# The last block's output product in two halves of the context, and weight splits placed one step later

**Trace summary.** How to read it: one execution, slowest core, us unless ns; L and a number is a source line. 1 busy time by engine, 2 the same in 40 slices (tenths; PEclk the granted TensorE clock), 3 DMA queues, 4 the chain that set the end, 5 groups by cost and what they waited for, 6 DMA issues and landing times.

```text
span 833.1 us, 16688 instructions
## 1 busy us (share of the span) xinstructions
PE 787.1 (94%) x5912; PEld 545.3 (65%) x5912; DVE 655.3 (79%) x1580; ACT 434.5 (52%) x918; POOL 233.5 (28%) x286
## 2 busy tenths in 40 slices
PE   4799999998998999998999999999999999999997
PEld 3579898897886889885655555555554555555545
DVE  5777877668767676776699998999999899999733
ACT  3341423313433332322277765777776677777884
POOL 0664755535344353422011111111010000100021
PEclk9999999998999999999999999999999999999999
DMA  9700000003021222652434331445553323211011
GB/s 313 249 0 2 0 2 0 1 1 121 1 66 62 76 76 77 168 150 74 114 78 89 78 77 30 99 102 123 108 117 70 76 53 66 55 28 26 5 25 51
DMA packets 65314, 60.60 MB, mean 73 GB/s; under 512 B 39889, under 2 KB 49873, under 8 KB 64145
## 3 DMA queue, kind: packets, MB, share of 16 engines
q1 hardware_dynamic: 65232, 59.55, 28.2%
HBM read 44.71 MB, written 18.74 MB: 76 GB/s over the span
## 4 chain that ended last, share of the span: by engine, by line
PE 46%; DVE 7%; issue 2%; ACT 2%; SPq 1%; POOL 1%; DMA 0%; ACTq 0%; DVEq 0%; POOLq 0%
PE bank L986 17%; PE bank L953 7%; PE pairB L953 4%; PE pairA L953 4%; DVE mxp L1409 3%; PE bank L964 3%; PE bank L588 3%; PE pairB L964 2%; PE pairA L964 2%; DVE junk L1415 1%; PE pairA L588 1%; PE pairB L588 1%; ACT pr L1142 1%; SPq L725 1%; SPq L759 1%
## 5 line engine op out<-in xcount | busy, mean ns | idle before, releaser
L1142 ACT ACTIVATE pr<-bank 128x512 f32<-128x512 f32 (+3 forms) x268 | 140.2, 549 | 53.0 <-PE bank L964 51.0
L986 PE MATMUL bank<-pr,vv 128*32 128x256 f32 (+1 forms) x2304 | 164.3, 373 | 2.1 <-ACT cxT L1152 2.1
L1569 POOL TENSOR_SCALAR_AFFINE_SELECT pr<-pr 128x256 f32<-128x256 f32 x128 | 50.6, 406 | 370.7 <-ACT pr L1142 370.3
L1142 ACT ACTIVATE pr<-pairB 128x512 f32<-128x512 f32 (+3 forms) x187 | 97.2, 538 | 35.3 <-PE pairB L964 31.4
L1409 DVE TENSOR_REDUCE mxp<-bank 128x1 f32<-128x512 f32 x162 | 108.5, 684 | 7.4 <-PE bank L953 7.0
L1142 ACT ACTIVATE pr<-pairA 128x512 f32<-128x512 f32 (+3 forms) x185 | 99.6, 551 | 23.7 <-PE pairA L964 20.4
L986 PEld LDWEIGHTS bank<-pr,vv 128*32 128x32 f32 x2304 | 65.7, 109 | 69.7 <-issue 30.9
L1409 DVE TENSOR_REDUCE mxp<-pairB 128x1 f32<-128x512 f32 x112 | 75.8, 683 | 2.8 <-PE pairB L953 2.6
L1409 DVE TENSOR_REDUCE mxp<-pairA 128x1 f32<-128x512 f32 x110 | 74.4, 683 | 0.7 <-PE pairA L953 0.7
L1415 DVE CUSTOM_DVE_ANT_0 junk<-bank,cmask 128x384 bf16<-128x384 f32 (+3 forms) x128 | 62.8, 506 | 9.9 <-PE bank L953 9.0
L1524 POOL TENSOR_TENSOR hT<-hr,hT 128x512 fp32r<-128x512 f32 x36 | 46.5, 1292 | 65.2 <-ACT hT L1062 65.2
(11 more groups left out here) (213 smaller groups left out, 1778.5 us busy)
## 6 DMA issues: line engine op xcount, KB each, us to landing
scr_k<-qks SPq DMA_DIRECT2D x24, 256.0 KB
qs_early<-scr_q SPq DMA_DIRECT2D x44, 126.0 KB
scr_q<-qks SPq DMA_DIRECT2D x18, 256.0 KB
ks_late<-scr_k SPq DMA_DIRECT2D x12, 384.0 KB
ks<-scr_k SPq DMA_DIRECT2D x8, 512.0 KB
ks_late<-scr_k SPq DMA_DIRECT2D x8, 512.0 KB
qs_early<-mall SPq DMA_DIRECT2D x176, 0.5 KB, 2.0
qs_late<-scr_q SPq DMA_DIRECT2D x20, 126.0 KB
```

What stands on the lines that cost most here:

```text
L986: mm = pe.matmul(bank[0][32 * c:32 * c + 32, lo - hf * 2 * P:2 * P], vv[:, kt, 2 * p + e, :], pr[:, g % 4, e, lo:(hf + 1) * 2 * P], start= ...
L1142: act.activation(pr[:, g % 4, e, off:], bank_of(step, e)[:, off:], ACT.Exp, scale=QK_SCALE)\
L1569: pool.affine_select(out=square, in_=square, compare_op=ALU.is_ge, fill=0.0, base=0, pattern=[[0, 2], [1, P]], channel_multiplier=-1).then ...
```

**Old kernel.**

| | before |
|---|---|
| median of 3 runs | 832.93 us (832.77 to 833.58) |
| profiled execution's own time | 835.29 us |
| its span | 833.1 us |
| granted TensorE clock, mean | 0.992 |
| TensorE (PE) busy | 787.1 us, 94% |
| VectorE (DVE) busy | 655.3 us, 79% |
| ScalarE (ACT) busy | 434.5 us, 52% |
| GpSimd (POOL) busy | 233.5 us, 28% |

**Task.**

```python
xn = _layernorm(x)
x = x + attn0(xn) + ffn0(xn)
xn = _layernorm(x)
x = x + attn1(xn) + ffn1(xn)

# attn1: 16 heads of 16
q = xn @ W_q.T
c_kv = xn @ W_dkv.T
k, v = c_kv @ W_uk.T, c_kv @ W_uv.T
scores = q @ k.T                       # per head, causal
ctx = softmax(scores / 4) @ v          # (2048, 256)
return ctx @ W_o_w.T + W_o_b
```

**Change tried.** In stage 1, the split of the third part of the gate and up weights moves behind the third projection and the first feed-forward tile, and the split of the layer-0 output weight behind the third feed-forward tile; GpSimd's first product waits for the split of the second part, not the third. The last block's combination weights are computed after its last feed-forward tile. In stage 2, for block 0, the scaling of the down weights moves behind feed-forward tile 2, and their low part behind tile 3. In stage 3, the last block's output product is done by halves of the context: `ga` transposes and splits one half of the context's columns for two tiles, `gb` multiplies the first half (heads 0 to 7), `gc` the second half into the same bank, and adds. The first half's `ga` steps stand ahead of the last products of the attention, and `gb` 0 and 1 ahead of the wait for the last normalising. The split context has four buffers in place of two.

```diff
 def stage1_plan():
-            ("proj", 1), ("wh", 2, 2), ("wh", 3, 2), ("w", 2, 2), ("w", 3, 2), ("proj", 2), ("ffn", 0, 0), ("ffn", 0, 1),
-            ("proj", 3), ("wh", 5), ("w", 5),
-            ("ffn", 0, 2), ("wp", 0), ("ffn", 0, 3), ("ls", 1), ("wp", 1), ...
+            ("proj", 1), ("wh", 2, 2), ("wh", 3, 2), ("proj", 2), ("ffn", 0, 0), ("w", 2, 2), ("w", 3, 2), ("ffn", 0, 1),
+            ("proj", 3),
+            ("ffn", 0, 2), ("wh", 5), ("w", 5), ("wp", 0), ("ffn", 0, 3), ("ls", 1), ("wp", 1), ...
...
-    plan += [("ffn", b, 3), ("comb", b), ("ffn", b, 4), ("kv", b), ...
-    plan += [..., ("ffn", b, 7), ("ffn", b, MS), ("oT", 0, 0), ("oT", 0, 1)]
+    plan += [("ffn", b, 3), ("ffn", b, 4), ("kv", b), ...
+    plan += [..., ("ffn", b, 7), ("ffn", b, MS), ("comb", b), ("oT", 0, 0), ("oT", 0, 1)]

 def stage2_plan():
-        plan += scaled + gated(b, 2) + high + [("k", b, 0), ("vs", b)] + lower + gated(b, 3) + nxt["oT"] + nxt["oT'"]
+        plan += gated(b, 2) + scaled + high + [("k", b, 0), ("vs", b)] + gated(b, 3) + lower + nxt["oT"] + nxt["oT'"]

 def stage3_plan():
-    main += products + [("cx", *steps[-1])] + [x for _, x in extras] + [("ct", *steps[-1])] + finish(final)
+    main += [("ga", 0, 0), ("ga", 0, 1)] + products + [("cx", *steps[-1])] + [x for _, x in extras] + [("ct", *steps[-1])]
+    main += [("gb", 0), ("gb", 1), ("ga", 1, 0), ("ga", 1, 1), ("gb", 2), ("gb", 3)] + [("gc", i) for i in range(TPB)]

-        fT = sb("fT", [P, 2, 2, KD, P], F32R, s23)
+        fT = sb("fT", [P, 4, 2, KD, P], F32R, s23)

 # TensorE
+                elif kind == "ga":
+                    _, k, half = step
+                    wait(pe, "cx_norm", ("ct", FINISH[-1], (k + 1) * PAIRS // KD - 1))
+                    wait_bank(pe, step)
+                    for t in range(2):
+                        mm = pe.transpose(bank_of(step)[:, tiles(t)], cx[:, CONTEXT[FINISH[-1]], 2 * half + t, tiles(k)], ident[:])
+                    mm.then_inc(S["end_turned"], 1)
+                elif kind in ("gb", "gc"):
+                    half, t = divmod(step[1], 2)
+                    k = int(kind == "gc")
+                    wait(pe, "end_lo", ("ga", k, half))
+                    if kind == "gb":
+                        wait_bank(pe, step)
+                    for n, (a, c) in enumerate(PASSES):
+                        mm = pe.matmul(bank_of(step)[:, 0:D], fT[:, 2 * (1 - k) + half, a, t, :], wo1[:, c, k, :],
+                                       start=kind == "gb" and n == 0, stop=kind == "gc" and n == len(PASSES) - 1)
+                    if kind == "gc":
+                        mm.then_inc(S["end_done"], 1)
 # ScalarE
+                elif kind == "ga":
+                    _, k, half = step
+                    wait(act, "end_turned", step)
+                    if k:
+                        wait(act, "fin_done", ("fb", FINISH[-2], 2 + half))
+                    act.activation(fT[:, 2 * (1 - k) + half, HI], bank_of(step)[:, 0:2 * P].rearrange("p (i t) -> p i t", i=2),
+                                   ACT.Copy).then_inc(S["end_hi"], 1)
 # VectorE
+                elif kind == "ga":
+                    _, k, half = step
+                    wait(dve, "end_hi", step)
+                    to = fT[:, 2 * (1 - k) + half]
+                    low(to[:, LO], bank_of(step)[:, 0:2 * P].rearrange("p (i t) -> p i t", i=2), to[:, HI], "end_lo")
+                elif kind == "gc":
+                    i = step[1]
+                    wait(dve, "end_done", step)
+                    dve.wait_ge(S[f"fin_stored{i}"], 16 * (NB - 1))
+                    dve.tensor_tensor(yo[:, i, :], bank_of(step)[:, 0:D], x[:, TPB * FINISH[-1] + i, :], ALU.add)\
+                        .then_inc(S["end_sum"], 1)
 # GpSimd, first projection
-                        wait(pool, "w_lo", ("w", 3, 2))
+                        wait(pool, "w_lo", ("w", 3, 1))
```

More of the change, by code:

```diff
@@ L85, in stage1_plan @@
             ("wh", 2, 0), ("wh", 3, 0), ("w", 2, 0), ("w", 3, 0), ("proj", 0), ("wh", 2, 1), ("wh", 3, 1), ("w", 2, 1), ("w", 3, 1),
-            ("proj", 1), ("wh", 2, 2), ("wh", 3, 2), ("w", 2, 2), ("w", 3, 2), ("proj", 2), ("ffn", 0, 0), ("ffn", 0, 1),
-            ("proj", 3), ("wh", 5), ("w", 5),
-            ("ffn", 0, 2), ("wp", 0), ("ffn", 0, 3), ("ls", 1), ("wp", 1), ("ffn", 0, 4), ("wp", 2), ("ffn", 0, 5), ("ln", 1),
+            ("proj", 1), ("wh", 2, 2), ("wh", 3, 2), ("proj", 2), ("ffn", 0, 0), ("w", 2, 2), ("w", 3, 2), ("ffn", 0, 1),
+            ("proj", 3),
+            ("ffn", 0, 2), ("wh", 5), ("w", 5), ("wp", 0), ("ffn", 0, 3), ("ls", 1), ("wp", 1), ("ffn", 0, 4), ("wp", 2), ("ffn", 0, 5), ("ln", 1),
             ("ffn", 0, 6), ("ffn", 0, 7)]
@@ L108, in stage1_plan @@
         plan += [("ffn", b, i), ("proj", n + i + 1)]
-    plan += [("ffn", b, 3), ("comb", b), ("ffn", b, 4), ("kv", b), ("kvx",), ("qT", 0, 0), ("qT", 0, 1), ("ffn", b, 5)]
-    plan += [("out", 0, 0), ("ffn", b, 6), ("out", 0, 1), ("ffn", b, 7), ("ffn", b, MS), ("oT", 0, 0), ("oT", 0, 1)]
+    plan += [("ffn", b, 3), ("ffn", b, 4), ("kv", b), ("kvx",), ("qT", 0, 0), ("qT", 0, 1), ("ffn", b, 5)]
+    plan += [("out", 0, 0), ("ffn", b, 6), ("out", 0, 1), ("ffn", b, 7), ("ffn", b, MS), ("comb", b), ("oT", 0, 0), ("oT", 0, 1)]
     plan += [("w2", 0), ("w2", 1), ("w2s",), ("w2", 2), ("w2", 3), ("down", n), ("wo", 0, 0), ("wo", 0, 1), ("ls2", 0)]
@@ L223, in products_time @@
         return columns + 128 if kind != "pv" else columns + columns // 2 + 64
-    return {"ct": 256, "fa": 384, "fb": 1024}.get(kind, 0)
+    return {"ct": 256, "fa": 384, "fb": 1024, "ga": 384, "gb": 512, "gc": 512}.get(kind, 0)
 def finish(j):
@@ L274, in stage3_plan @@
             limit += [begins[loaded] if loaded < len(steps) else len(maxima)] * (len(main) - len(limit))
-    final = steps[-1][0]
-    main += products + [("cx", *steps[-1])] + [x for _, x in extras] + [("ct", *steps[-1])] + finish(final)
+    main += [("ga", 0, 0), ("ga", 0, 1)] + products + [("cx", *steps[-1])] + [x for _, x in extras] + [("ct", *steps[-1])]
+    main += [("gb", 0), ("gb", 1), ("ga", 1, 0), ("ga", 1, 1), ("gb", 2), ("gb", 3)] + [("gc", i) for i in range(TPB)]
     def total(amounts):
@@ L323, in stage3_plan @@
             plan.append(s)
-            if b == len(main) and s[0] == "fb":
-                plan += [("fo", *f[1:]) for f in main[:main.index(s) + 1] if f[0] == "fb" and ("fo", *f[1:]) not in plan]
+            if s == ("ga", 1, 0):
+                plan += [("fo", *f[1:]) for f in main if f[0] == "fb" and ("fo", *f[1:]) not in plan]
+            elif s[0] == "gc":
+                plan.append(("go", s[1]))
         take(len(units))
@@ L343, in share_banks @@
             continue
-        if kind not in ("sx", "sxd", "mx", "ct", "fa", "fb", "dm"):
+        if kind == "gc":
+            shared[s] = shared["gb", s[1]]
+            te += 400
+            continue
+        if kind not in ("sx", "sxd", "mx", "ct", "fa", "fb", "dm", "ga", "gb"):
             continue
@@ L357, in share_banks @@
             free[shared[s][0]] = ve + 200
-        elif kind == "dm":
-            te += 1100
+        elif kind in ("dm", "gb"):
+            te += 1100 if kind == "dm" else 400
             free[shared[s][0]] = 1 << 30
@@ L416 @@
     "fo": [],
+    "ga": [("end_turned", 1), ("end_hi", 1), ("end_lo", 1)],
+    "gb": [],
+    "gc": [("end_done", 1), ("end_sum", 1)],
+    "go": [],
 }
@@ L626, in build @@
                      "out": "nat_free", "wo": "nat_free", "v": "nat_free", "d1": "nat_free",
-                     "mx": "mx_red", "ct": "cx_norm", "fa": "fin_lo", "fb": "fin_sum",
+                     "mx": "mx_red", "ct": "cx_norm", "fa": "fin_lo", "fb": "fin_sum", "ga": "end_lo", "gc": "end_sum",
                      "dm": "ffn_added", "f1": "h2_raw", "sx": "p_exp{}", "sxd": "p_exp{}"}
@@ L635, in build @@
         for s in plan:
-            if s[0] == "d1" and s[2] == 1:
+            if s[0] == "gc":
+                banks_of[s] = shared[s]
+                holder.update({i: (s, e) for e, i in enumerate(banks_of[s])})
+                continue
+            elif s[0] == "d1" and s[2] == 1:
                 banks_of[s] = banks_of["d1a", *s[1:]]
@@ L764, in _ @@
                     sp.dma_start(out_v[:, TPB * j + i, :], yo[:, i, :]).then_inc(S[f"fin_stored{i}"], 16)
+                elif step[0] == "go":
+                    i = step[1]
+                    wait(sp, "end_sum", ("gc", i))
+                    sp.dma_start(out_v[:, TPB * FINISH[-1] + i, :], yo[:, i, :]).then_inc(S[f"fin_stored{i}"], 16)
             for i in range(TPB):
```

**Outcome.** Change in run time: -0.67%.

The changed kernel took 827.65 us (median of 7 runs, 825.73 to 830.65), the one before beside it 833.18 us (7 runs). The ratio is 0.9933, with a 95% interval from 0.9917 to 0.995: 5.6 us less, somewhere between 4.2 and 6.9.

A forecast was written before the change was run, and what follows sets the result against it. The prediction took TensorE, busy for 94% of the span, to bound the kernel. Its terms, 2.0 + 1.0 + 1.3 = 4.3 us less, gave 828.6 us, with a range of 825.6 to 831.3.

The forecast's parts named there:

- The start: First block, stage 1: DVE starts 3 to 4 us sooner, most eaten again by splits beside GpSimd; 2.0 us kept.
- The scaling of the down weights: Stage 2, ahead of tile 2: 1.75 us of DVE work leaves the path, transposes waited 1.98 us; 1.0 us kept.
- The combination step: Last block's combination weights, computed after its last feed-forward tile: worth nothing that could be counted.
- The end: Last normalising to last addition: about 1.9 us less, early transposes delay the final products some 0.6 us; net 1.3 us.
- An early gain carries to the end: Later stages are TensorE-bound, so time won early should remain at the kernel's finish; no size of its own.
- The way to a slower kernel: Slowed splits and waiting tanh stall the first block, early transposes delay the last context: 834.4 us; slower given 0.04.
- The sum: Whole kernel: 2.0 + 1.0 + 1.3 = 4.3 us less, so 828.6 us.

**Why the prediction was right, and where its sum fell short.**

The kernel before took 832.93 us and the forecast was 828.6; 827.65 us was measured, 5.6 us less than the 833.18 us beside it, and 827.36 us a second time. **The main cause of the measured gain is the shortened waits at the two ends of the kernel: with only the new places of the weight splits (and GpSimd's earlier release) and the output product done by halves, and nothing else of the change, it took 828.34 us, 4.5 us less (3.3 to 5.6).** The steps of the forecast, one by one:

- *The start, 2.0 us, after part of the earlier start is eaten by slower splits and a waiting tanh.* Right in size and in mechanism: alone it measured 2.3 us (1.2 to 3.3). With the start alone the bias addition came 4.4 us earlier (29.37 to 24.97 us), somewhat more than the 3 to 4 us of the forecast, and TensorE's wait of 2.64 us for it was gone. In the changed kernel 2.01 and 0.92 us of new waits stood behind the splits. What is left by 65 us is 2.2 us, an estimate from single executions: in the four profiled kernels with the new start the same product came 2.2 to 2.6 us earlier than in the profile before, in the three others with the old start 0.3 to 0.5 us earlier. A split that started while GpSimd's product ran took 1.49 us in place of 0.95, and GpSimd's product beside the split ahead of it 1.55 in place of some 0.74. The Trainium skill, GPSIMD Engine Reference, section "Specifications", names the SBUF interfaces as shared with VectorE and contended by VectorE instructions with two SBUF inputs; the split is one of those, and the trace agrees.
- *The scaling of the down weights, 1.0 us.* The wait was read rightly: GpSimd's gating took 2.71 us beside the scaling, and with the scaling moved alone TensorE's wait fell from 1.98 to 0.60 us. The size is open. In the three profiled kernels with the scaling moved 1.7 us are won at this place, more than the forecast kept; but the time of ten runs with the scaling alone moved did not change (ratio 1.0, 0.9987 to 1.0013), and no run shows where the 1.7 us went. The whole change is 1.0 us faster than the change without this and the combination step, with intervals that overlap.
- *The combination step, nothing.* Right: 2.14 us of wait became 0.98 us, and 1.05 us appeared 18 us later; alone the ratio was 1.0004 (0.9994 to 1.0014).
- *The end, 1.9 us less 0.6 us.* Right in mechanism, and its net of 1.3 us is what was measured alone (0.5 to 2.1). In the traces both terms were somewhat off: the chain from the last normalising shrank by 2.35 us (5.85 to 3.50) and the early transposes cost 0.43 us, so 1.92 us net, and the other three profiled kernels with the halved product show the same 1.9 us.
- *An early gain carries to the end.* The traces bear it out: with the start alone, the same TensorE products start 2.5 us earlier than before at 65 us, and still 2.5 us earlier at 203 us.
- *The way to a slower kernel, 834.4 us.* Both of its mechanisms are in the traces, the slowed split with the waiting tanh and the early transposes that delay the last context, but each took less than was won at the same place, as the lines above say.
- *The sum, 4.3 us.* Too small by 1.3 to 1.9 us: it stands at the edge of the first interval (4.2 to 6.9) and outside the second (5.1 to 7.3). Sized from the traces, the start with 2.2, the scaling with 1.7 and the end with 1.9 us make 5.8 us, by which the terms for the scaling and the end were kept too small. That is an estimate from single executions, and the ten runs with the scaling alone speak against its part of it, so how the missing time divides stays open. TensorE's clock, for which the sum had no term, is not what it lacked: at mean clocks of 0.994 before and 0.993 or 0.994 after, the medians are 833.18 and 827.68 us, 5.5 us apart. The clock moves single runs: within the changed kernel, the five runs with a clock of 0.996 took 825.7 to 827.4 us, the six with 0.993 or 0.994 took 827.6 to 828.0, and the one with 0.990 took 830.65. The twelve runs of the changed kernel had mean clocks of 0.9937 and 0.9952, those of the kernel before 0.9914 and 0.9917; which edit raises it is not shown. Nor does a wait settle the clock behind it: after a wait of 1.93 us at the same place, six products took 2.66 us in one trace and 1.65 us in another.

The Trainium skill, TensorE: Matmul & The Clock Gate, section "What's actually happening", says that the same kernel measures different counts of matmuls at the lower clock when it starts. The traces agree, and show it in the middle of the kernel too: the changed kernel, unaltered, spent 17 us of one execution at 1.2 GHz behind its first 20 us, and 7 us of another.

**What to carry to other kernels.**

A wait of the bottleneck engine is worth what is left after the next engine's queue has been followed a few steps further: here 2.64 and 2.96 us of waits gave 2.3 us, one of 2.14 us gave nothing, since the work only moved, and one of 1.98 us gave 1.7 us in a trace and nothing that ten runs could show. At this kernel's end, where little is left to hide behind, splitting the product by what is ready early turned waiting into work, and it paid even though the early half delayed the last input by 0.43 us. Before a difference of 1 or 2 us is put down to an edit or to the clock, compare runs of both kernels at the same granted clock: the two profiled executions stood 2.1 and 3.0 us above the medians of their kernels, and the second of the changed kernel at its median.

**What was not expected of the hardware.**

A slow stretch costs less where TensorE waits for another engine behind it. In the kernel before TensorE waits twice in stage 2, 1.98 us ahead of the transposes and 1.48 us some products later, and the clock did not fall there. With the start alone the clock fell to 0.50 between the two. First two lines of the kernel before, then the same products with the start alone:

```profile
263.49 0.63 PE L910 MATMUL bank<-cT,wk 128*128 128x512 f32 x2
265.59 1.65 PE L588 MATMUL pairB<-xT,wg 128*128 128x512 f32 x6 [1.48 <-DVE tg L1383]
```

```profile
259.47 0.62 PE L910 MATMUL bank<-cT,wk 128*128 128x512 f32 x2
259.94 1.66 PE L588 MATMUL pairB<-xT,wg 128*128 128x512 f32 x6
```

Ahead of the slow stretch the kernel with the start alone was 5.65 us ahead; the stretch put it 1.6 us back, to 4.02 us, and at the next line it was 5.65 us ahead again, since the wait of 1.48 us was gone. Three other profiled kernels with the scaling in its old place had a slow stretch at the same place, and it cost them 0.1 us or less. With the scaling moved that wait is gone, and one of 0.63 to 0.67 us stands just ahead of its place, so a stretch there would find less to hide behind; none of the three traces has one, so this is not shown.

So the mean clock does not fix the time. Six runs with the scaling alone moved, all at 0.992, took 831.8 to 833.9 us. In the kernel before, seven runs at 0.988 to 0.990 took 0.8 us more (medians) than seven at 0.994; in the changed kernel six runs at 0.993 or 0.994 took 1.3 us more than five at 0.996, for half the difference in clock. That the changed kernel has fewer waits left to absorb a slow stretch would explain this, but it is argued and not shown.
